# An attention set-up on one core: inputs split piece by piece, and scratch written later

## The chip, the cores and the metric

The kernel runs on one core of one Trainium2 chip. The metric is the device time of one execution in microseconds (us). The core has TensorE (matmul), VectorE, ScalarE, GpSimd and SyncE, each with its own instruction stream; they meet through semaphores. DMA transfers are issued by SyncE (its queue is called the queue below) and by GpSimd (the gathers by index), and share 16 DMA engines.

## The reference, cut to what matters

Eight sequences of 128 tokens and width 512 pass through four residual blocks:

```python
x = x + ffn0(attention(x, Wq, Wk, Wv, Wo, k_cache, v_cache, pages, lengths))
x = x + lora1(sign1(x))
x = x + experts2(adapter2(x))
x = x + experts_lora3(gated3(x))
# attention, per sequence: 32 query heads, 8 key heads, head size 128,
q, k = rope(rmsnorm(x @ Wq.T)), rope(rmsnorm(x @ Wk.T));  v = x @ Wv.T
k_all, v_all = concat(k_cache[pages], k), concat(v_cache[pages], v)   # 512 + 128 keys
out = softmax(mask(q @ k_all.T / sqrt(128))) @ v_all @ Wo.T
```

The change lies in what precedes the attention, and in where the first `x` of the residual is loaded.

## The kernel before, in words

`attention` runs 64 steps, key head by key head and within it sequence by sequence (step t: head t // 8, sequence t % 8). Products are made in a three-part form: every operand is split into a high part (ScalarE, a copy to a rounded type, helper `hi`, L415) and a low part (VectorE, operand minus high part, helper `lo`, L555), and TensorE adds high x high, high x low and low x high.

The steps are software-pipelined in cycles c from -2 to 65 (`CYCLES`). In a cycle TensorE does, in this order and interleaved: the output product of step c-2 (L327), the transposes of the probabilities and the value product of step c-1 (L308, L314), the scores of step c (L301), the transposes of the gathered keys (L377) and of the new K and Q (L391, L395) of step c+1, and the Q, then K/V products of step c+2 (L292, `project`). Q of step c+2 goes through an `x_pk` packet (x, high and low part, 512 KB) that the queue brings from `x_scr` in DRAM. Every engine's order is written out by hand, cycle by cycle; nothing is planned by a scheduler.

- ScalarE, late in each cycle: high part of the values, then the high part of the weight piece of step c+10 (`piece`, 320 KB, 8 pieces make up a head's weights), output, new K, Q, and last the squares of Q of step c+2. Each waits for its turn in this order.
- VectorE in each cycle: rope of step c+1 (L560 to L562, with `tab`), output sum (L594), for each head the low part of the turned probabilities and the row minimum of the scores (L577), low part of the transposed keys, the scaling of the probabilities (L609), low parts of values, output, new K, Q, weight piece.
- GpSimd: the root of the squares, both halves of the rope's end (L270, L273), four gathers of keys of step c+2 and four of values of step c+1 (L257).
- SyncE in each cycle: the tables of step c+3 (`packet_tab`, 256 KB from `tab_scr`), the mask of step c+2 (`packet_mask`), weight piece c+12, x packet c+4.

Ahead of the cycles lies the set-up, which is one chain. The queue loads all of x transposed (L174, 2 MB, into the probability buffer), lengths, page numbers (L179, four loads whose elements are single 4-byte words) and three rows. VectorE waits for all of these, splits x into `x_stage` (L491, L493), makes the gather indices (L496 to L500), mask and angles (to L531). SyncE then loads the first head's weights (L188, 2.6 MB, into the same probability buffer) and writes the split x to `x_scr` (L189, 4 MB). ScalarE makes sine and cosine (L409, L410), VectorE multiplies them into the tables, in the buffer `y` (L538 to L544), which go to `tab_scr` (L193); then VectorE splits the first weights (L547, L549), and fills `y` with zeros (L552), as the head sums are added up there. Pieces 8 and 9, x packets 0 and 1 (after `x_scr` has landed), tables and masks 0 and 1 (after `tab_scr`) come last in the queue (L196 to L205).

The middle part (`middle`) begins after a barrier. It loads the residual x into `xs` (L718, two parts, and L730, six), GpSimd adds a bias row to it (L761), and VectorE adds each first product (L998). Its first product needs `w_int` (L715), turned into floats by ScalarE (L888); `w_sc` follows behind the last part of xs.

## Time and profile before

| | us |
|---|---|
| median of 3 runs | 1949.58 (1947.63 to 1952.54) |
| the profiled execution | 1947.76, its span 1946.0 |
| TensorE busy (matmul) | 1780.4, 91% of the span |
| VectorE, ScalarE, GpSimd busy | 1252.8, 876.8, 842.8 |

The span runs from the first to the last instruction that the profile shows. The attention fills it to about 1191, `middle` starts there. PE is TensorE, PEld its weight loads, DVE VectorE, ACT ScalarE, POOL GpSimd, SP SyncE. "Idle before" is the time an engine stood still ahead of an instruction, with what it waited for.

### The profile page before, as it was taken

The page shows a single profiled execution, that of the slowest core. Times are in us where ns is not written, and L with a number is a line of the kernel's source. Part 1 is how long each engine was busy: PE and PEld are TensorE (multiplying, and loading weights), DVE is VectorE, ACT ScalarE, POOL GpSimd, SP SyncE. Part 2 cuts the span into 40 slices and gives each one's busy share as a digit, 9 for nine tenths or more (in the row PEclk, how much of TensorE's full clock was granted, in tenths as well). Part 3 has the DMA queues.
Part 4 walks back from the last instruction along what each step waited for, and adds up shares of the span by engine and source line. Part 5 has one row for each costly group of instructions (what it writes and reads, how often), then busy time and mean ns, then how long its engine had stood idle before and what let it go on. Part 6 is the DMA issues. An engine that isn't in the chain of part 4 may idle for free. (4 is left out here: it accounts for less than half of the span.)

```text
span 1946.0 us, 27255 instructions
## 1 busy us (share of the span) xinstructions
PE 1780.4 (91%) x9657; PEld 1528.1 (79%) x9657; DVE 1252.8 (64%) x2478; ACT 876.8 (45%) x2183; POOL 842.8 (43%) x831
## 2 busy tenths in 40 slices
PE   0499999999999999999999996997899967998998
PEld 0488888888888888888888884785788855876886
DVE  3688888888888888888888874654434335322322
ACT  0366666666666666666666552533100004322321
POOL 1487777777777777777777742200000002000000
PEclk9999999999999999999999998999599978997998
DMA  4633333333333333333332303612201030210210
...
DMA packets 72437, 192.54 MB, mean 99 GB/s; under 512 B 19152, under 2 KB 19664, under 8 KB 68224
## 3 DMA queue, kind: packets, MB, share of 16 engines
...
q14 instruction: 51, 0.42, 0.1%
...
## 5 line engine op out<-in xcount | busy, mean ns | idle before, releaser
L292 PE MATMUL att_ps<-att_w,att_x_pk 128*128 128x512 f32 (+1 forms) x1536 | 300.9, 345 | 68.0 <-DMA att_x_pk<-x_scr 65.8
L415 ACT ACTIVATE att_pt<-att_ps 128x512 fp32r<-128x512 f32 x320 | 191.8, 600 | 306.3 <-PE att_ps L308 306.1
L292 PEld LDWEIGHTS att_ps<-att_w,att_x_pk 128*128 128x128 f32 x1536 | 237.0, 191 | 95.5 <-issue 68.1
L555 DVE TENSOR_TENSOR att_pt<-att_ps,att_pt 128x512 fp32r<-128x512 f32 x320 | 220.9, 691 | 132.3 <-ACT att_pt L415 132.2
L257 POOL DMA_INDIRECT att_v_raw<-in_v_cache,att_idx_all x256 | 265.5, 1037 | 77.9 <-issue 77.9
L257 POOL DMA_INDIRECT att_k_raw<-in_k_cache,att_idx_all x256 | 251.4, 982 | 102.9 <-issue 68.8
L301 PE MATMUL att_ps<-att_kt,att_qt 128*128 128x320 f32 x1536 | 287.0, 322 | 1.5 <-DVE att_low L577 0.9
L314 PE MATMUL att_ps<-att_pt,att_v 128*128 128x512 f32 x960 | 279.8, 399 | 3.4 <-DVE att_pt L555 3.4
L301 PEld LDWEIGHTS att_ps<-att_kt,att_qt 128*128 128x128 f32 x1536 | 226.3, 189 | 2.3 <-DVE att_low L577 1.1
L432 ACT ACTIVATE att_prob<-att_prob,att_low 128x640 f32<-128x640 f32 x256 | 210.9, 824 | 19.5 <-DVE att_low L577 19.5
L577 DVE CUSTOM_DVE_ANT_0 att_prob<-att_ps,att_mask 128x640 f32<-128x640 f32 x256 | 208.3, 814 | 0.5 <-PE att_ps L301 0.5
L327 PE MATMUL att_ps<-att_w,att_ot 128*128 128x512 f32 x768 | 193.2, 401 | 7.4 <-DVE att_ot L555 7.4
L308 PE MATMUL att_ps<-ident,att_prob 128*128 128x128 f32 x1280 | 191.4, 272 | 0.2 <-DVE att_qt L555 0.2
L308 PEld LDWEIGHTS att_ps<-ident,att_prob 128*128 128x128 f32 x1280 | 158.8, 140 | 35.2 <-issue 0.4
L314 PEld LDWEIGHTS att_ps<-att_pt,att_v 128*128 128x128 f32 x960 | 167.3, 188 | 23.2 <-DVE att_pt L555 3.3
L1128 PE MATMUL moe_ps<-moe_we,moe_ct 128*128 (+1 forms) x768 | 176.2, 392 | 0.3 <-DVE moe_logit L1189 0.3
L327 PEld LDWEIGHTS att_ps<-att_w,att_ot 128*128 128x128 f32 x768 | 141.8, 191 | 36.6 <-DVE att_ot L555 8.7
L1128 PEld LDWEIGHTS moe_ps<-moe_we,moe_ct 128*128 128x128 f32 x768 | 145.4, 189 | 30.7 <-DVE moe_logit L1189 0.3
L609 DVE TENSOR_SCALAR att_prob<-att_prob,att_inv 128x640 f32<-128x640 f32 x256 | 137.1, 598 | 2.3
L1554 PE MATMUL glu_ps<-glu_xt,glu_w_gu 128*128 x480 | 122.9, 406 | 16.4 <-DVE glu_w_b L1674 16.1
L1554 PEld LDWEIGHTS glu_ps<-glu_xt,glu_w_gu 128*128 128x128 f32 x480 | 92.8, 194 | 40.1 <-issue 18.1
L1212 DVE SCALAR_TENSOR_TENSOR xs<-moe_ps,moe_weight,xs 128x512 f32<-128x512 f32 x64 | 48.0, 750 | 110.0 <-PE moe_ps L1128 110.0
...
## 6 DMA issues: line engine op xcount, KB each, us to landing
...
att_mask<-mask_scr SPq DMA_DIRECT2D x64, 320.0 KB, 3.4
att_w_raw<-in_w_all SPq DMA_DIRECT2D x56, 320.0 KB, 2.9
...
```

The lines of the kernel that those rows point to most:

```text
L257: pool.indirect_dma_start(out=raw[:, t % 2, k, :], out_offset=None, in_=rows, in_offset=bass.IndirectOffsetOnAxis(ap=idx_all[:, t, k:k + 1 ...
L292: mm = pe.matmul(ps[:, out:out + n], x_pk[:, t % 2, a, k, :], weights(t, b, col + k * n, n), start=(i == 0 and k == 0), stop=(i == 2 and k ...
L301: mm = pe.matmul(ps[:, base + half * 512:base + half * 512 + HALF_KEYS], qt[:, a, h * P:(h + 1) * P], kt[:, b, keys], start=(i == 0), stop ...
L308: mm = pe.transpose(ps[:, out + h * P:out + (h + 1) * P], prob[:, t % 2, h, k * P:(k + 1) * P], ident[:, :])
L314: mm = pe.matmul(ps[:, PS_O:PS_O + REP * P], v[:, t % 2, a, k, :], pt[:, k % 2, b, :], start=(k == 0 and i == 0), stop=(k == KB - 1 and i ...
L327: mm = pe.matmul(ps[:, PS_O:PS_O + D_MODEL], ot[:, a, h * P:(h + 1) * P], weights(c - 2, b, WO0 + h * D_MODEL, D_MODEL), start=(i == 0 and ...
L415: act.activation(out, src, ACT.Copy).then_inc(done, 1)
L432: act.activation(prob[:, c % 2, h, :], prob[:, c % 2, h, :], ACT.Exp, bias=low[:, c % 2, h:h + 1], scale=-1.0, accum_out=total[:, c % 2, h ...
L555: dve.tensor_tensor(out, src, high.bitcast(F32), ALU.subtract).then_inc(done, 1)
L577: dve.tensor_tensor_reduce(out=prob[:, c % 2, h, :].rearrange("p (a k) -> p a k", a=2), in0=score_banks(h), in1=mask[:, c % 2, :].rearrang ...
L1128: mm = pe.matmul(ps[:, b * 512:(b + 1) * 512], ct[:, b, a, c * P:(c + 1) * P], rhs, start=(i == 0 and c == 0), stop=(i == 2 and c == CH - 1))
L1554: pe.matmul(out, w, xt[:, b, c, bass.ds(h * HALF, HALF)], start=(q == 0 and c == 0), stop=False)
```

## The change

- The inputs of the set-up have semaphores of their own, and the small loads go first; the page numbers come as one load of a row to all partitions, and VectorE picks each quarter's words in four casts.
- x comes in eight parts and the first weights in eight pieces. ScalarE makes each high part, VectorE each low part. x goes into `xs` (now allocated ahead of the attention), the weights as before into the probability buffer. The split x of sequences 0 and 1 is written straight into the packets `x_pk`; that of 2 to 7 into buffers that the loop uses only later (`pt`, `ot`, `v`, `w`), and from there to `x_scr`, block by block, with waits in ScalarE's stream ahead of the first reuse.
- The low parts of x 2 to 7 and of weights 5 to 7 stand in cycle -1 of VectorE, behind the rope of step 0.
- GpSimd makes the K half of the tables, VectorE the Q half; tables 0 and 1 are copied on VectorE into `tab` instead of being read back.
- The residual is loaded into `xs` at the end of the set-up, in one load of 2 MB, and `middle` no longer loads it.
- `y` is not zeroed; the first head's outputs are copied into it.
- The keys of step 0 are gathered ahead of GpSimd's half of the tables.

```diff
+    def x_split(b):
+
+        if b < 2:
+            return x_pk[:, b, :, :, :].rearrange("p a c n -> p a (c n)")
+        if b < 4:
+            return pt[:, b - 2, :, :]
+        if b == 4:
+            return ot[:, :, :]
+        if b == 5:
+            return v[:, 1, :, 0:CH, :].rearrange("p a c n -> p a (c n)")
+        return w[:, 1, :, b * PIECE:b * PIECE + D_MODEL]
...
+    def make_tables(eng, i, col):
...
+        half = P // 2
+        sin = flat(ra).rearrange("p (b n) -> p b n", b=NB)
+        cos = flat(rb).rearrange("p (b n) -> p b n", b=NB)
+        w1 = w_raw[:, 0, col:col + half].rearrange("p (a n) -> p a n", a=1).to_broadcast([P, NB, half])
+        w2 = w_raw[:, 0, col + half:col + P].rearrange("p (a n) -> p a n", a=1).to_broadcast([P, NB, half])
+        eng.tensor_tensor(tables[:, :, i, 0:half], cos, w1, ALU.mult).then_inc(tab_part, 1)
+        eng.tensor_tensor(tables[:, :, i, half:P], cos, w2, ALU.mult).then_inc(tab_part, 1)
+        eng.tensor_tensor(tables[:, :, i + 1, 0:half], sin, w2, ALU.mult).then_inc(tab_part, 1)
+        eng.tensor_tensor(tables[:, :, i + 1, half:P], sin, w1, ALU.mult).then_inc(tab_part, 1)
...
-        sp.dma_start(x_raw, io["xT"]).then_inc(load, 16)
-        sp.dma_start(len_i[:, :], io["lens"].rearrange("(a b) -> a b", a=1).to_broadcast([P, NB])).then_inc(load, 16)
-        sp.dma_start(len_col[:, 0:1], io["lens"].rearrange("(b a) -> b a", a=1)).then_inc(load, 16)
-        with nc.allow_non_contiguous_dma(reason="page numbers, a few words"):
-            for r in range(P // PSIZE):
-                sp.dma_start(table_sb[r * PSIZE:(r + 1) * PSIZE, :, :],
-                             io["block_table"].rearrange("b (k r) -> r b k", r=P // PSIZE)[r:r + 1].to_broadcast(
-                                 [PSIZE, NB, KBC])).then_inc(load, 16)
...
-        sp.wait_ge(x_split, 2)
-        sp.dma_start(w0_raw.rearrange("p (n c) -> p n c", n=NB), io["w_all"][0:NB].rearrange("n p c -> p n c")).then_inc(first_w, 16)
-        sp.dma_start(x_scr.rearrange("b p n -> p b n"), x_stage.rearrange("p b a n -> p b (a n)").bitcast(F32)).then_inc(scr_x, 16)
+        sp.dma_start(table_sb[:, :, :].rearrange("p b n -> p (b n)"),
+                     io["block_table"].rearrange("(a b) n -> a (b n)", a=1).to_broadcast([P, NB * NPP])).then_inc(page_in, 16)
+        sp.dma_start(len_i[:, :], io["lens"].rearrange("(a b) -> a b", a=1).to_broadcast([P, NB])).then_inc(len_in, 16)
...
+        def x_part(b):
+            sp.dma_start(x_raw[:, b * D_MODEL:(b + 1) * D_MODEL], io["xT"][:, b * D_MODEL:(b + 1) * D_MODEL]).then_inc(x_in[b], 16)
+
+        def first_piece(n):
+            sp.dma_start(w0_raw[:, n * PIECE:(n + 1) * PIECE], io["w_all"][n]).then_inc(first_w[n], 16)
+
+        x_part(0)
+        for n in range(5):
+            first_piece(n)
+        x_part(1)
+        for n in range(5, NB):
+            first_piece(n)
+        for b in range(2, NB):
+            x_part(b)
...
         sp.wait_ge(mask_done, 2)
         sp.dma_start(mask_scr, sq[0:NB, :, :].rearrange("p a b -> p (a b)")).then_inc(scr_mask, 16)
         sp.wait_ge(tab_done, 4)
         sp.dma_start(tab_scr.rearrange("b p n -> p b n"), tables.rearrange("p b f n -> p b (f n)")).then_inc(scr_tab, 16)
...
+        for b in range(2):
+            sp.dma_start(x_scr[b].rearrange("p (a n) -> p a n", a=2), x_split(b).bitcast(F32)).then_inc(scr_x[b], 16)
         piece(NB)
         piece(NB + 1)
-        sp.wait_ge(scr_x, 16)
-        for t in range(2):
-            packet(t)
-        sp.wait_ge(scr_tab, 16)
         sp.wait_ge(scr_mask, 16)
         for t in range(2):
-            packet_tab(t)
             packet_mask(t)
+        for b in range(2, NB):
+            sp.wait_ge(x_lo, b + 1)
+            sp.dma_start(x_scr[b].rearrange("p (a n) -> p a n", a=2), x_split(b).bitcast(F32)).then_inc(scr_x[b], 16)
+        sp.dma_start(xs[:, :], io["x"]).then_inc(res_in, 16)
 
         for c in CYCLES:
             if is_step(c + 1) and is_step(c + 3):
                 sp.wait_ge(dve_rq, c + 2)
+                if c < 0:
+                    sp.wait_ge(scr_tab, 16)
                 packet_tab(c + 3)
             if is_step(c) and is_step(c + 2):
                 sp.wait_ge(dve_low, 4 * c + REP)
...
                 piece(c + AHEAD + 2)
             if is_step(c + 4):
                 sp.wait_ge(pe_kv, c + 3)
+                if c + 4 < NB + 2:
+                    sp.wait_ge(scr_x[(c + 4) % NB], 16)
+                if c < 0:
+                    sp.wait_ge(scr_x[c + 2], 16)
                 packet(c + 4)
+        sp.wait_ge(res_in, 16)
 
 
...
 
         pool.wait_ge(idx_sem, HK)
+        gather(k_rows, k_raw, 0, k_land)
+        pool.wait_ge(norm_in, 48)
+        pool.wait_ge(act_pre, 2)
+        make_tables(pool, 0, P)
         for c in CYCLES:
             if is_step(c + 1):
                 pool.wait_ge(act_sq, c + 2)
@@ -272,7 +314,7 @@
                 pool.wait_ge(pool_sum, c + 2)
                 pool.tensor_tensor(rc[:, :, :], rc[:, :, :], rinv[:, 0:REP + 1].unsqueeze(2).to_broadcast([P, REP + 1, P]),
                                    ALU.mult).then_inc(pool_rope, 1)
-            if is_step(c + 2):
+            if is_step(c + 2) and c + 2 > 0:
                 need(pool, pe_kt, c + 1)
                 gather(k_rows, k_raw, c + 2, k_land)
             if is_step(c + 1):
...
-        pe.wait_ge(w0_split, 2)
         pe.wait_ge(pool_pre, 5 + P // PSIZE)
 
...
             if proj:
-                pe.wait_ge(x_land[c % 2], landed(c + 2))
+                if c < 0:
+                    pe.wait_ge(x_lo, c + 3)
+                    pe.wait_ge(w0_lo, 4)
+                else:
+                    pe.wait_ge(x_land[c % 2], landed(c))
                 need(pe, dve_rq, c + 2)
                 if (c + 2) % NB == 0 and c + 2 >= NB:
                     pe.wait_ge(dve_w, split_of(c + 2 + 4))
@@ -399,20 +446,38 @@
...
+                if c < 0:
+                    pe.wait_ge(w0_lo, 5)
...
+        def hi(out, src, done):
+            act.activation(out, src, ACT.Copy).then_inc(done, 1)
+
+        def x_high(b):
+            act.wait_ge(x_in[b], 16)
+            hi(x_split(b)[:, 0, :], x_raw[:, b * D_MODEL:(b + 1) * D_MODEL], x_hi)
+
+        def first_high(n):
+            act.wait_ge(first_w[n], 16)
+            hi(piece_cols(n, 0), w0_raw[:, n * PIECE:(n + 1) * PIECE], w0_hi)
+
+        x_high(0)
+        for n in range(3):
+            first_high(n)
         act.wait_ge(angles, 1)
         act.activation(flat(ra), flat(ra), ACT.Sin).then_inc(act_pre, 1)
         act.activation(flat(rb), flat(rb), ACT.Sin).then_inc(act_pre, 1)
-        act.wait_ge(w0_split, 2)
-        act.wait_ge(scr_mask, 16)
-
-        def hi(out, src, done):
-            act.activation(out, src, ACT.Copy).then_inc(done, 1)
+        for n in range(3, 5):
+            first_high(n)
+        x_high(1)
+        for n in range(5, NB):
+            first_high(n)
+        for b in range(2, NB):
+            x_high(b)
...
@@ -424,6 +489,8 @@
             def turned(k):
                 if pv:
                     act.wait_ge(pe_t, t * KB + k + 1)
+                    if t == 0 and k < 2:
+                        act.wait_ge(scr_x[2 + k], 16)
                     hi(pt[:, k % 2, 0, :], ps[:, PS_RING[k % 2]:PS_RING[k % 2] + REP * P], act_t)
...
                 hi(v[:, c % 2, 0, :, :], v_raw[:, c % 2, :, :], act_v)
             if is_step(c + AHEAD):
                 act.wait_ge(w_land[c % 2], landed(c + AHEAD) - landed(NB) + 16)
-                if c == -2:
-                    act.wait_ge(scr_x, 16)
+                if c + AHEAD in (NB + 6, NB + 7):
+                    act.wait_ge(scr_x[c + AHEAD - NB], 16)
                 hi(piece_cols(c + AHEAD, 0), w_raw[:, c % 2, :], act_w)
             if pv:
                 act.wait_ge(pe_o, t + 1)
+                if t == 0:
+                    act.wait_ge(scr_x[4], 16)
...
+        x_low(0)
+        for n in range(5):
+            first_low(n)
+        x_low(1)
         dve.wait_ge(act_pre, 2)
-        sin = flat(ra).rearrange("p (b n) -> p b n", b=NB)
-        cos = flat(rb).rearrange("p (b n) -> p b n", b=NB)
-        for i, col in ((0, P), (2, 2 * P)):
...
+        make_tables(dve, 2, 2 * P)
         dve.wait_ge(tab_part, 8)
         for i in (1, 3):
             dve.tensor_scalar(tables[:, :, i, 0:half], tables[:, :, i, 0:half], -1.0, None, ALU.mult).then_inc(tab_done, 2)
-
-        dve.wait_ge(first_w, 16)
-        dve.tensor_copy(w[:, 0, 0, :], w0_raw).then_inc(w0_split, 1)
-        dve.wait_ge(w0_split, 1)
-        dve.tensor_tensor(w[:, 0, 1, :], w0_raw, w[:, 0, 0, :].bitcast(F32), ALU.subtract).then_inc(w0_split, 1)
-        dve.wait_ge(scr_tab, 16)
-        dve.wait_ge(scr_mask, 16)
-        dve.memset(y[:, :], 0.0).then_inc(y_zero, 1)
-
-        def lo(out, src, high, done):
-            dve.tensor_tensor(out, src, high.bitcast(F32), ALU.subtract).then_inc(done, 1)
+        dve.wait_ge(tab_done, 4)
+        for b in range(2):
+            link(dve.tensor_copy(tab[:, b, :, :], tables[:, b, :, :]))
...
             if turn:
-                dve.wait_ge(tab_land[(c + 1) % 2], landed(c + 1))
+                if c >= 1:
+                    dve.wait_ge(tab_land[(c + 1) % 2], landed(c - 1))
                 need(dve, pool_sum, c + 1)
                 dve.wait_ge(act_vn, c + 2)
                 rope(c + 1, 0, 0, 1, ps[:, PS_K:PS_K + P].rearrange("p (h d) -> p h d", h=1)).then_inc(dve_rk, 1)
                 dve.wait_ge(act_sq, c + 2)
                 rope(c + 1, 1, 2, REP, ps[:, PS_Q:PS_Q + REP * P].rearrange("p (h d) -> p h d", h=REP)).then_inc(dve_rq, 1)
+            if c == -1:
+                for b in range(2, 4):
+                    x_low(b)
+                for n in range(5, NB):
+                    first_low(n)
+                for b in range(4, NB):
+                    x_low(b)
             if is_step(c - 2):
                 dve.wait_ge(pe_wo, c - 1)
                 if c - 2 >= NB:
                     dve.wait_ge(dve_y, c - 2 - NB + 1)
                 cols = y[:, (c - 2) % NB * D_MODEL:((c - 2) % NB + 1) * D_MODEL]
-                dve.tensor_tensor(cols, cols, ps[:, PS_O:PS_O + D_MODEL], ALU.add).then_inc(dve_y, 1)
+                if c - 2 < NB:
+                    dve.wait_ge(scr_tab, 16)
+                    dve.tensor_copy(cols, ps[:, PS_O:PS_O + D_MODEL]).then_inc(dve_y, 1)
+                else:
+                    dve.tensor_tensor(cols, cols, ps[:, PS_O:PS_O + D_MODEL], ALU.add).then_inc(dve_y, 1)
...
             sp.dma_start(dst, io[name].rearrange("(a n) -> a n", a=1).to_broadcast([dst.shape[0], io[name].shape[0]])).then_inc(small_land, 16)
         sp.dma_start(m_raw[:, 0, :], io["w_int"]).then_inc(m_land[0], 16)
         row(rows[:, 1, :], "bias0")
-        for b in range(2):
-            sp.dma_start(cols(xs, b), cols(io["x"], b)).then_inc(x_land[b % 2], 16)
         sp.dma_start(gate[:, :, :], io["gate1"].rearrange("(a b) n -> a b n", a=1).to_broadcast([P, NB, LORAS1])).then_inc(gate_land, 16)
         row(rows[:, 0, :], "scale0")
         row(rows[:, 2, :], "bias1c")
@@ -725,9 +802,6 @@
         sp.dma_start(was_raw[:, :, :].rearrange("p c r -> p (c r)"), io["w_as1"]).then_inc(small_land, 16)
         sp.dma_start(bs_raw[SLOTS * RANK1:P, :], io["w_bs1"]).then_inc(small_land, 16)
         sp.dma_start(l_raw[:, 0, :], io["w_a1"]).then_inc(l_land[0], 16)
-        for b in range(2, NB):
-            sp.wait_ge(x_land[b % 2], 16 * (b // 2))
-            sp.dma_start(cols(xs, b), cols(io["x"], b)).then_inc(x_land[b % 2], 16)
         sp.dma_start(l_raw[:, 1, :], io["w_sc"]).then_inc(l_land[1], 16)
         sp.dma_start(m_raw[:, 1, :], io["mask"][0]).then_inc(m_land[1], 16)
         sp.wait_ge(pe_at, CH)
@@ -757,7 +831,6 @@
         pool.wait_ge(pool_lane, 1)
         pool.wait_ge(pool_gcol, CH)
         for b in range(NB):
-            pool.wait_ge(x_land[b % 2], 16 * (b // 2 + 1))
             pool.tensor_tensor(cols(xs, b), cols(xs, b), rows[:, 1, :], ALU.add).then_inc(pool_x0, 1)
         pool.tensor_copy(ids_f[:, :], ids[:, :]).then_inc(pool_ids, 1)
         pool.wait_ge(pool_ids, 1)
```

## Rows read from the trace of the kernel before

**Rows 1.** Busy time per stretch: start:end, length, then busy us (count) per engine, clock, DMA share, GB/s.
```profile
0.00:100.00 100.00, 26.68 (x146) 22.26 (x147) 54.35 (x88) 19.71 (x60) 28.27 (x39) 1.00 0.54 184
200.00:300.00 100.00, 100.00 (x610) 88.68 (x609) 83.97 (x180) 64.27 (x180) 72.57 (x71) 1.00 0.37 115
```

**Rows 2.** Waits in the first 110 us: total us, times, longest.
```profile
PE att_ps L292 <- DMA att_x_pk<-x_scr: 65.8, 1, 65.8
```

**Rows 3.** SyncE's queue in order of time: start, us, engine, line, what.
```profile
2.08 11.34 SPq L179 DMA_DIRECT2D att_table_sb<-in_block_table  x4
...
35.69 0.38 SPq L188 DMA_DIRECT2D att_prob<-in_w_all  x1
36.12 0.58 SPq L189 DMA_DIRECT2D x_scr<-att_w  x1
```

**Rows 4.** VectorE and ScalarE in the set-up, in order of time.
```profile
35.58 0.17 DVE L496 CAST att_rb<-att_table_sb 128x32 f32<-128x32 int32 x1
...
44.66 0.43 DVE L531 TENSOR_SCALAR att_ra<-att_ra 128x512 f32<-128x512 f32 x1
...
45.66 0.61 ACT L410 ACTIVATE att_rb<-att_rb 128x512 f32<-128x512 f32 x1
...
51.31 0.76 DVE L544 TENSOR_SCALAR y<-y 128x512 f32<-128x512 f32 x2
...
54.84 5.49 DVE L549 TENSOR_TENSOR att_w<-att_prob,att_w 128x5120 fp32r<-128x5120 f32 x1
```

**Rows 5.** DMA: two stretches, ScalarE's first piece, the page's median landing of pieces.
```profile
30.00:40.00 10.00, 0.00 (x0) 0.00 (x0) 9.52 (x21) 0.00 (x0) 2.21 (x2) 1.00 0.30 92
50.00:60.00 10.00, 0.00 (x0) 0.00 (x0) 9.86 (x6) 0.00 (x0) 0.00 (x0) 1.00 1.03 404
...
63.67 0.74 ACT L415 ACTIVATE att_w<-att_w_raw 128x640 fp32r<-128x640 f32 x1 [17.40 <-DMA att_w_raw<-in_w_all]
...
att_w_raw<-in_w_all SPq DMA_DIRECT2D x56, 320.0 KB, 2.9
```

**Rows 6.** The ramp, from the first squares to the first transposed probabilities.
```profile
70.90 0.28 ACT L418 ACTIVATE att_sq<-att_ps 128x128 f32<-128x128 f32 x1 [6.50 <-PE att_ps L292]
...
74.38 0.41 DVE L562 TENSOR_TENSOR att_rb<-att_ps,att_tab 128x256 f32<-128x256 f32 x1
...
80.07 1.15 PE L301 MATMUL att_ps<-att_kt,att_qt 128*128 128x320 f32 x6
...
86.95 3.01 PE L292 MATMUL att_ps<-att_w,att_x_pk 128*128 128x512 f32 x12
...
92.65 0.30 PE L391 MATMUL att_ps<-ident,att_rc 128*128 128x128 f32 x1 [2.69 <-POOL att_rc L273]
...
95.00 0.63 PE L308 MATMUL att_ps<-ident,att_prob 128*128 128x128 f32 x4 [0.19 <-DVE att_qt L555]
```

**Rows 7.** VectorE's scalings of steps 0 and 1, GpSimd beside, and GpSimd's bias additions.
```profile
89.09 4.23 DVE L609 TENSOR_SCALAR att_prob<-att_prob,att_inv 128x640 f32<-128x640 f32 x4
89.37 1.67 POOL L270 TENSOR_TENSOR att_rc<-att_ra,att_rb 128x640 f32<-128x640 f32 x1
...
106.33 2.55 DVE L609 TENSOR_SCALAR att_prob<-att_prob,att_inv 128x640 f32<-128x640 f32 x4
...
L761 POOL TENSOR_TENSOR xs<-xs,mid_rows x8: 1272/1369/2263, 1205.2 to 1216.4; 128x512 f32<-128x512 f32 x8
```

**Rows 8.** TensorE after a pause, and a stretch with its granted clock.
```profile
1172.55 4.60 PE L327 MATMUL att_ps<-att_w,att_ot 128*128 128x512 f32 x12 [2.64 <-DVE att_ot L555]
...
1200.00:1205.00 5.00, 4.02 (x11) 3.16 (x12) 2.03 (x5) 2.38 (x3) 0.89 (x4) 0.50 0.75 204
```

**Rows 9.** The middle part's start.
```profile
1201.27 11.62 SPq L730 DMA_DIRECT2D xs<-in_x  x6
...
1220.67 1.91 ACT L888 ACTIVATE mid_wc<-mid_l_raw 128x2048 fp32r<-128x2048 f32 x1 [7.08 <-DMA mid_l_raw<-in_w_sc]
...
1210.00:1240.00 30.00, 26.97 (x156) 22.63 (x154) 25.16 (x38) 16.50 (x26) 13.68 (x13) 1.00 0.78 280
```

64 lines of the change are left out of this document (35 added, 29 removed).

## The prediction

> **What bounds the kernel now.** Busy time by stretch comes first [rows 1]: between 200 and 1100 us TensorE is busy in every microsecond, so the 64 attention steps run at its pace, and the change alters nothing in a steady step but queue traffic. In the first 100 us it is busy for 26.7. The waits of that stretch say why [rows 2]: TensorE's first matmul starts at 65.8, released by the packet `att_x_pk` read from `x_scr`. Then SyncE's queue in order of time [rows 3] gives three lumps: the four page-table loads take 11.34 us of issue alone; the first weights go out at 35.69 and the 4 MB `x_scr` write at 36.12; tables and packets stand behind it, and ScalarE gets piece 8, issued behind the tables, only at 63.67 [rows 5]. After the attention, the middle part loads the residual again from the queue and TensorE is idle 3.0 us between 1210 and 1240 [rows 9].
>
> The first two steps of the ramp [rows 6] are the ruler: TensorE is in its full rhythm from the transposes of step 0's probabilities at 95.00. The gain in attention is 95.0 minus the new time of that same instruction. Because the loop is bound by TensorE, a shift there should stay whole to the end.
>
> **The change part by part, as a clock from 0** (the numbered paragraphs are called parts below).
>
> 1. Small loads. The 4-byte page loads (four DMAs, 11.34 us of issue) become one broadcast of 512 bytes a partition, issued first at 0.75. The trace has no such load; the nearest are 320 KB pieces, 2.9 us to landing [rows 5]. Ends: 1.5 and 5 us; I take 2.5, landing at 3.3. Then VectorE's set-up: from the cast at 35.58 to the end of the last clip at 45.09 it took 9.5 us [rows 4]; three more quarter casts add 0.6. Angles at 13.4, both sines 1.2 us later, 14.6. Hidden beside it: 4.7 MB of x parts and first weight pieces (2.1 + 2.6). At 0.365 MB a us (part 3) they take some 13 us; the first x and five pieces, 1.9 MB, are in at about 11. ScalarE's high parts of x 0 and weights 0 to 2 fit before the sines.
>
> 2. VectorE between angles and tables: low parts of x 0 and 1 and of weights 0 to 4. The whole subtraction took 5.49 us for 5120 columns [rows 4], 0.69 for 640 and 0.55 for 512; with a start of 0.06 each 0.75 and 0.6: 3.75 + 1.2. Eight table products filled the 5.0 us from 46.27 to 51.31, where the two sign flips begin and take 0.76 [rows 4], so its half is 4 x 0.6. Together 8.1, so 21.5 if nothing disturbs. GpSimd makes the other four (1.37 us median for such a shape, up to 2.26 [rows 7]) at the same time, from 14.6. What that costs is not in the trace of before; its ends are 0 and 4 x 1.3 = 5.2 us. The nearest rows: four scalings took 4.23 us while GpSimd ran its rope (from 89.37, both operations, until just before 92.65: some 3.1 us) and 2.55 a step later, 1.7 more for 3.1 [rows 6, 7]. The same share of GpSimd's 5.3 is 3.0. Tables done at 24.5. GpSimd's half therefore saves next to nothing (2.4 us off VectorE, 3.0 on).
> The Trainium skill, "SBUF — State Buffer", section "Who interferes with whom", says that a VectorE operation with two SBUF inputs and a GpSimd operation that reads SBUF exclude each other for the whole instruction. The rows show lengthened operations on both sides but not a full block; by the rule alone the term would be 5.2 here, and the forecast 2.2 us later.
>
> 3. First product. TensorE needs low parts of x 0 and weights 0 to 3, so Q of step 0 runs at about 18 and K/V at 20 to 23, hidden. But ScalarE's squares of it stand in program order behind the high part of piece 8, and SyncE issues piece 8 only behind the tables (2.10 MB) and two x blocks (1.05 MB). Queue rate: flow began 2.0 us after the issue at 35.69 (0.92 MB had moved by 40.0, 2.3 us at the 404 GB/s of a full stretch), and first weights 2.62, `x_scr` 4.19, gather 0.26, tables 2.10 and piece 0.33 = 9.50 MB were in at 63.67: 0.365 MB a us [rows 3, 5]. So piece 8 lands at 24.5 + 2.0 + 3.48/0.365 = 36.0. That is the new wait at the head of everything: behind it on ScalarE wait squares, K/V evictions, and through them rope, GpSimd, TensorE.
>
> 4. From piece 8: its high part 0.74 [rows 5]; then from the first square at 70.90 to the rope's end at 74.79 3.9 us, 0.3 of it a wait for the K/V product that is now done [rows 6]. Rope of step 0 ends at 36.0 + 4.3 = 40.3; before, at 74.8.
>
> 5. The late splits: low parts of x 2 to 7 and weights 5 to 7 stand right behind the rope on VectorE, 6 x 0.6 + 3 x 0.75 = 5.9, and in front of the low parts of K transposed, K new and Q transposed, which TensorE needs for scores. GpSimd's two rope operations (some 3 us) run beside them; by the share of part 2 they add 1.5. VectorE is through at 47.7, scores of step 0 begin after another 1.6, at 49.3 (before: 80.07 [rows 6]; earlier by 30.8).
>
> 6. The queue again. Packet 2 (x of step 2, for the Q product that began 6.9 us after the scores, at 86.95 [rows 6]) is issued behind x blocks 4 to 7, the whole residual and piece 10. Block 4 goes out at 40.3 + 4.1 + 1.5 = 45.9, flow from 47.9; blocks 2.10, residual 2.10, gathers that share the engines 0.52, piece 0.33, packet 0.52 = 5.57 MB, 15.3 us: it lands at 63.2. TensorE would want it at 49.3 + 6.9 = 56.2. A stall of 7.0, of which the residual's early load makes 5.7. GpSimd's wait of 2.7 us in this step [rows 6] is absorbed in it.
>
> 7. Clock. After a pause of 2.64 us at 1170 twelve matmuls took 4.60 us, where the twelve of 86.95 took 3.01; in the 5 us from 1200, where TensorE took up work again in the middle part, the granted clock was 0.50, the lower of the two levels (1.2 GHz), and 5 us of work at it lose 2.5 [rows 6, 8]. Of the ends 0 (no fall) and 2.5 I take 2.5, as the pause of part 6 is the longer one. The first pause, 23 to 40, costs Q of step 1, which lies beside the late splits: nothing.
> New time of the ruler: 63.2 + 3.0 + 2.5 + 2.3 (turn, K/V product, 92.65 to 95.00) = 71.0. Gain 24.0.
>
> 8. Small: the memset of y goes, inside the ruler; eight additions into y become copies of the same size on VectorE, nothing, hidden beside TensorE (VectorE is busy 84 of 100 us in the steady stretch [rows 1]); if that cover were gone, under 0.7 us each either way. The end wait for the residual is met a thousand us earlier, nothing.
>
> 9. Middle part: eight `xs` loads go (2.1 MB, the last six over 11.62 us of SyncE's time) [rows 9]. The first product still waits for `w_int`, which was ahead of them, so the start gains between 0 and 1. Later, the `w_sc` cast, whose load stood behind the xs loads, waited until 1220.67, and its low part fell into VectorE's fullest stretch. TensorE's idle time there [rows 9] bounds it. Ends 0 and 4, I take 2.
>
> Sum: 24 + 2 = 26 off the profiled execution's 1947.8 (its span of 1946.0 and 1.8 around it, which stay) gives 1921.8. The median of the runs is 1949.6, 1.8 above the profiled execution, so the same gain gives 1923.6; I say 1923.
>
> **Rivals.**
>
> A, the queue and the shared engines cost little. For: 404 GB/s between 50 and 60 us [rows 5]. Then tables are done at 21.5, piece 8 lands at 21.5 + 2 + 8.6 = 32.1, rope ends at 36.4, packet 2 lands at 40.5 + 2 + 5.57/0.404 = 56.3, and the clock doesn't fall: ruler at 56.3 + 3.0 + 2.3 = 61.6, gain 33, with 3 in the middle 36: 1913. Against: up to its landings the same queue averaged 0.365. Chance 0.2.
>
> B, everything in the queue and on VectorE goes the worse way: full blocks (2.2 more in part 2, 1.3 in part 5), small load landing 2 us later, tables and blocks at 0.32 MB a us (1.4 and 2.1 more): gain 26 - 9 = 17, 1933. Chance 0.17.
>
> C, slower. The new ramp leaves GpSimd and VectorE in a phase where GpSimd's rope meets VectorE's scalings, as in step 0 of before: 4.23 instead of 2.55, with TensorE waiting 2.69 us [rows 6, 7]. If each of some 62 steps kept such a wait, the price passes the gain of 26 from 0.42 us a step; at 1 us it is 1949.6 - 26 + 62 = 1986. Against: the ramp of before started in that phase and lost it in one step. Chance 0.03.
>
> D, no change: the early start is given back because something other than TensorE sets the steady step. Against: 100.00 of 100 us busy. 1949. Chance 0.02.
>
> Forecast 0.58 with its own range 1917 to 1930. A measurement of this kernel tells about 0.3% (6 us) from no change. Faster: forecast, A and B, 0.95; same 0.02; slower 0.03. The range reaches into A and B: 1911 to 1932.
>
> **What would show it.** TensorE's first matmul near 18 instead of 65.8, then a gap to about 40. ScalarE's longest wait for `att_w_raw` from `in_w_all`, ending near 36 (part 3). VectorE's nine subtractions between rope and K's low part, 6 to 8 us (part 5). A second TensorE pause of some 7 us ended by the DMA of `att_x_pk`, near 63, with a granted clock of 0.5 behind it (parts 6, 7). GpSimd's table operations above 1.4 us and VectorE's above 0.7 (part 2). In the middle, `w_sc` no longer waited for. I am wrong if packet 2 isn't waited for (then A), or if ScalarE's squares don't wait for piece 8, or if TensorE has gaps between 200 and 1100 us.

## The result, and the profile after

The changed kernel takes 1928.7 us (median of 4 runs, 1927.3 to 1929.6), against 1951.1 for the kernel before in the same comparison (1947.6 to 1952.8): a ratio of 0.9887, 95% interval 0.987 to 0.9904. The gain is 22.4 us, where the prediction's sum said 26. The time lies inside the range and inside the likeliest case's own range, 5.7 us later than the 1923 forecast: 3.6 of it is gain that did not come, 1.5 is that the kernel before measured 1951.1 here and not 1949.6, and 0.6 is the prediction's rounding of 1923.6 to 1923.

The profiled executions show less: 1947.8 before and 1929.6 after, 18.2 apart, because the profiled execution of before lies at the fast end of its runs and that of after is the slowest of its four. The ruler of the prediction, the first transposes of probabilities, avoids most of that: it moved from 95.00 [rows 6] to 73.78, by 21.2 us.

The first fence is the timeline of the changed kernel, all engines in one order of time (start, duration, engine, line, what; in brackets the idle time ahead and what ended it). Of this and of the later timelines only the rows that bear on the text are shown.

```profile
0.75 0.40 SPq L198 DMA_DIRECT2D att_table_sb<-in_block_table  x1
...
4.06 0.15 DVE L572 CAST att_tok<-att_row 128x1 f32<-128x1 int32 x1 [4.06 <-DMA att_table_sb<-in_block_table]
...
14.73 6.99 DVE L559 TENSOR_TENSOR att_w<-att_prob,att_w 128x640 fp32r<-128x640 f32 x5
15.55 1.86 POOL L187 TENSOR_TENSOR y<-att_rb,att_w_raw 128x512 f32<-128x512 f32 x1 [4.02 <-ACT att_rb L473]
20.04 5.87 PE L333 MATMUL att_ps<-att_w,att_x_pk 128*128 128x512 f32 x24 [20.04 <-DVE att_w L559]
...
26.70 0.38 SPq L236 DMA_DIRECT2D tab_scr<-y  x1
27.13 1.81 SPq L238 DMA_DIRECT2D x_scr<-att_x_pk  x2
28.98 2.55 SPq L222 DMA_DIRECT2D att_w_raw<-in_w_all  x2
...
37.97 0.74 ACT L458 ACTIVATE att_w<-att_w_raw 128x640 fp32r<-128x640 f32 x1 [15.73 <-DMA att_w_raw<-in_w_all]
38.62 0.26 ACT L483 ACTIVATE att_sq<-att_ps 128x128 f32<-128x128 f32 x1
...
41.60 0.41 DVE L630 TENSOR_TENSOR att_rb<-att_ps,att_tab 128x256 f32<-128x256 f32 x1
41.93 2.64 DVE L559 TENSOR_TENSOR att_pt<-xs,att_pt 128x512 fp32r<-128x512 f32 x2
44.49 3.35 DVE L559 TENSOR_TENSOR att_w<-att_prob,att_w 128x640 fp32r<-128x640 f32 x3
48.47 0.32 SPq L246 DMA_DIRECT2D x_scr<-att_ot  x1
51.64 1.42 SPq L247 DMA_DIRECT2D xs<-in_x  x1
51.73 2.34 PE L342 MATMUL att_ps<-att_kt,att_qt 128*128 128x320 f32 x12 [2.37 <-DVE att_qt L559]
54.50 0.63 SPq L225 DMA_DIRECT2D att_x_pk<-x_scr  x1
66.82 4.91 PE L333 MATMUL att_ps<-att_w,att_x_pk 128*128 128x512 f32 x12 [9.42 <-DMA att_x_pk<-x_scr]
73.78 0.63 PE L349 MATMUL att_ps<-ident,att_prob 128*128 128x128 f32 x4
```

Two engines tell the story. VectorE's set-up starts at 4.06 and not at 35.58 [rows 4], and TensorE's first product at 20.04 and not at 65.8 [rows 2]: 45.8 us earlier. At the ruler 21.2 are left. The other 24.5 were given back on the way. From the first product to the first squares it now takes 18.6 us, before 5.1 [rows 2, 6]: 13.5 are lost there, where ScalarE stands 15.73 us in front of piece 8, which SyncE issued at 28.98 behind the tables and two x blocks. From the squares to the scores it takes 13.1 us, before 9.2: 3.9 for the late low parts on VectorE. From the scores to the ruler it takes 22.05 us, before 14.93: 7.1, where TensorE stands 9.42 us in front of packet 2, which SyncE issued at 54.50 behind x blocks 4 to 7, the whole residual and piece 10.

The next view is of stretches (start:end, length, busy us and count per engine, granted clock, DMA share, GB/s). While ScalarE waits for piece 8 and TensorE for packet 2 the DMA engines are 1.03 and 0.98 busy and move 357 and 362 GB/s, so both waits are for bytes, not for a forgotten release. The product that follows the second pause runs in a stretch whose granted clock is 0.59, near the lower level of 1.2 GHz. In the steady stretch TensorE has no gap, as before [rows 1].

```profile
29.00:38.00 9.00, 0.00 (x0) 0.00 (x0) 0.00 (x0) 0.03 (x1) 0.00 (x0) 0.55 1.03 357
...
56.00:67.00 11.00, 1.58 (x12) 1.34 (x11) 5.51 (x11) 4.30 (x9) 9.31 (x10) 0.71 0.98 362
...
66.00:72.00 6.00, 5.18 (x16) 4.13 (x17) 0.25 (x1) 0.16 (x2) 3.85 (x4) 0.59 0.87 313
200.00:300.00 100.00, 100.00 (x608) 88.66 (x607) 84.24 (x183) 62.34 (x175) 70.99 (x71) 1.00 0.38 118
```

The middle part, in the timeline of after:

```profile
1173.35 0.33 SPq L794 DMA_DIRECT2D mid_m_raw<-in_w_int  x1
...
1180.29 3.63 PE L874 MATMUL mid_ps<-mid_wk,mid_at 128*128 128x512 f32 x8 [3.29 <-ACT mid_wk L961]
...
1189.73 3.02 PE L885 MATMUL mid_ps<-ident,mid_l_raw 128*128 128x128 f32 x16 [3.54 <-DMA mid_l_raw<-in_w_a]
...
1196.62 1.91 ACT L961 ACTIVATE mid_wc<-mid_l_raw 128x2048 fp32r<-128x2048 f32 x1
...
1214.73 3.02 PE L874 MATMUL mid_ps<-mid_wc,mid_at 128*128 128x512 f32 x12
```

And the same points in the timeline of before:

```profile
1191.92 0.33 SPq L715 DMA_DIRECT2D mid_m_raw<-in_w_int  x1
...
1200.98 3.75 PE L801 MATMUL mid_ps<-mid_wk,mid_at 128*128 128x512 f32 x8 [5.86 <-ACT mid_wk L888]
1208.27 1.97 PE L812 MATMUL mid_ps<-ident,mid_l_raw 128*128 128x128 f32 x16
...
1233.80 3.02 PE L801 MATMUL mid_ps<-mid_wc,mid_at 128*128 128x512 f32 x12
```

`w_sc` is no longer waited for: its cast at 1196.62 has no bracket, where before it had waited 7.08 us [rows 9]. Yet from the issue of `w_int` to the first product with `wc` there are 41.4 us, before 41.9. The transposes of `w_a` show why: they start 16.4 us after the start of this part in both kernels (1189.73 - 1173.35 and 1208.27 - 1191.92). Before, the first product began 9.1 us after the start and TensorE reached `w_a` as it came in; now it begins 6.9 us after the start, and TensorE then waits 3.54 us for `w_a`.

### The profile page after: what moved, and what is told of

Same layout as the page of the kernel before. It is cut to its first block and busy times, and to the rows that moved or that the text cites. A ratio compares the mean times of both kernels' runs of the same rounds, so it can differ in the third digit from the quotient of the medians.

```text
span 1927.8 us, 27317 instructions
## 1 busy us (share of the span) xinstructions
PE 1787.3 (93%) x9657; PEld 1534.9 (80%) x9657; DVE 1250.8 (65%) x2490; ACT 887.4 (46%) x2200; POOL 846.8 (44%) x835
## 3 DMA queue, kind: packets, MB, share of 16 engines
q1 hardware_dynamic: 50576, 144.50, 21.7%
## 5 line engine op out<-in xcount | busy, mean ns | idle before, releaser
L295 POOL DMA_INDIRECT att_v_raw<-in_v_cache,att_idx_all x256 | 261.6, 1022 | 77.9 <-issue 77.9
L1627 PE MATMUL glu_ps<-glu_xt,glu_w_gu 128*128 x480 | 122.3, 404 | 16.8 <-DVE glu_w_b L1747 16.5
```

Of the source, the lines that this page charges most:

```text
L295: pool.indirect_dma_start(out=raw[:, t % 2, k, :], out_offset=None, in_=rows, in_offset=bass.IndirectOffsetOnAxis(ap=idx_all[:, t, k:k + 1 ...
L1627: pe.matmul(out, w, xt[:, b, c, bass.ds(h * HALF, HALF)], start=(q == 0 and c == 0), stop=False)
```

## The experiments

In each, the ruler is the start of the first transposes of probabilities. All are edits of the changed kernel except the first, which is an edit of the kernel before. Medians are of 4 runs (6 for e10), ratios are to the kernel before in the same comparison.

| kernel | median us | ratio, 95% | ruler |
|---|---|---|---|
| before | 1951.1 | | 95.00 |
| after | 1928.7 | 0.9887 (0.987 to 0.9904) | 73.78 |
| e1 page row only | 1932.2 | 0.9916 (0.9889 to 0.9943) | 77.37 |
| e2 residual late | 1921.0 | 0.9853 (0.9825 to 0.9882) | 67.11 |
| e3 tables on VectorE | 1927.2 | 0.9878 (0.9847 to 0.9908) | 70.94 |
| e4 pieces first | 1921.0 | 0.9861 (0.9832 to 0.9891) | 66.99 |
| e5 clock held | 1926.5 | 0.9878 (0.986 to 0.9896) | 71.48 |
| e6 splits behind | 1934.3 | 0.9908 (0.9884 to 0.9931) | 79.92 |
| e7 middle spaced | 1928.6 | 0.9893 (0.9874 to 0.9912) | 74.05 |
| e8 = e2 + e3 + e4 | 1914.7 | 0.9813 (0.9795 to 0.9831) | 59.34 |
| e9 packet 2 first | 1911.2 | 0.9800 (0.9784 to 0.9816) | 57.69 |
| e10 words again | 1945.5 | 0.9974 (0.9961 to 0.9988) | 93.04 |
| e11 splits in step 1 | 1914.7 | 0.9818 (0.9801 to 0.9834) | 53.89 |
| e12 piece 10 first | 1911.1 | 0.9807 (0.9785 to 0.9828) | 54.76 |

Take from the time of each profiled execution its ruler: what is left is 1852.8 us before, 1855.8 after, and between 1852.6 and 1857.6 in the others, e11 apart. So one execution differs from another by some 5 us behind the ruler, while e7, which has the changed kernel's ramp as it is, has its ruler within 0.3 us of it, and a shift of the ruler is the better measure of an edit to the ramp than the difference of two profiled times.

### e1: the page load alone

```
- four loads of page numbers, 4 bytes a descriptor
+ sp.dma_start(table_sb[...], io["block_table"] ... .to_broadcast([P, NB * NPP]))
- dve.tensor_copy(tf, table_sb[:, :, :])
+ for q in range(P // PSIZE):
+     dve.tensor_copy(tf[part, :, :], table_sb[part, ...][:, :, :, q])
```

> The kernel before with one edit: page numbers loaded as one row to all partitions, quarters picked by four casts. Theory: most of the change's 22 us is the 4-byte load that held the queue and VectorE until 28.9; VectorE then starts when x (2 MB) has landed, near 10, all that follows shifts by 19 us: about 1932. Rival: the gain comes from the piecewise chain and the skipped read-backs, and the next thing in the set-up (weights, x_scr) takes the page load's place: above 1943.

Measured: 1932.2 us, ruler at 77.37. This one edit to the kernel before brings 18.3 of the 22.4 us. Its timeline (VectorE's first large cast, TensorE's first product):

```profile
10.99 2.29 DVE L487 CAST att_w<-att_prob 128x4096 fp32r<-128x4096 f32 x1 [10.99 <-DMA att_w_raw<-in_q_norm]
...
47.61 7.08 PE L288 MATMUL att_ps<-att_w,att_x_pk 128*128 128x512 f32 x24 [47.61 <-DMA att_x_pk<-x_scr]
```

TensorE starts at 47.61, 27.6 us later than in the changed kernel, and is only 3.6 us later at the ruler. Splitting the set-up, the staging in tiles, the tables on two engines and the early residual together are worth those 3.6 us: medians of 1932.2 (1931.3 to 1933.7) and 1928.7 (1927.3 to 1929.6), from two comparisons whose intervals of the ratio overlap a little.

### e10: the words again, all else as changed

The edit, cut; one cast takes the place of the four, too.

```
- sp.dma_start(table_sb[...], ... .to_broadcast([P, NB * NPP])).then_inc(page_in, 16)
+ for r in range(P // PSIZE):
+     sp.dma_start(table_sb[r * PSIZE:(r + 1) * PSIZE, :, :], ... .to_broadcast([PSIZE, NB, KBC])).then_inc(page_in, 16)
```

> The changed kernel with the page numbers loaded again as four loads of 4-byte words, first in the queue; all else as changed. Theory (the single words were the cost, and the set-up is one chain behind them): VectorE's first cast begins near 20 instead of 4, everything follows, 1945 to 1950, about the kernel before. Rival (split by input, the rest runs around the slow load): under 1940.

Measured: 1945.5 us, 16.8 over the changed kernel, ruler at 93.04. The timeline:

```profile
0.74 8.54 SPq L200 DMA_DIRECT2D att_table_sb<-in_block_table  x4
9.33 4.63 SPq L203 DMA_DIRECT2D att_len_i<-in_lens  x1
...
23.04 0.15 DVE L575 CAST att_tok<-att_row 128x1 f32<-128x1 int32 x1 [23.04 <-DMA att_table_sb<-in_block_table]
```

Four loads of 1024 words, 4 KB each, land 19 us after the row of 64 KB did (23.04 against 4.06), and hold even the next issue on SyncE: the load of the lengths takes 4.63 us there, where it took 0.42. The ruler moves by 19.3. It is not the bytes: in the first 23 us of this run the DMA engines are 0.11 busy and move 6 GB/s. From both sides, then, the page load carries the change; all the rest of it, without the page load, is worth 5.1 us (1945.5 against 1950.6 for the kernel before in this comparison, ratio 0.9974, 0.9961 to 0.9988).

The Trainium skill, "DMA: Bandwidth & Descriptors", section "Rules for kernel authors", says that a last dimension that is not contiguous becomes one descriptor per element, and advises to make it contiguous. The traces agree: the page of e10 counts 54592 packets in the hardware queue (q1) and that of the changed kernel 50576, 4016 fewer, where 4096 words stand against 128 rows; and the row brings four times the bytes of the words and is there 19 us earlier.

### e2: the residual late

```
-        sp.dma_start(xs[:, :], io["x"]).then_inc(res_in, 16)
...
             if is_step(c + 4): ... packet(c + 4)
+            if c == 12:
+                sp.dma_start(xs[:, :], io["x"]).then_inc(res_in, 16)
```

> The changed kernel, residual load issued in cycle 12 of the loop instead of ahead of it. Theory (the queue ahead of packet 2 holds TensorE): the packet lands 5 to 6 us earlier, near 61 instead of 66.7, the pause of 9.4 us shrinks to about 4, the first transposes come 5 us earlier: about 1924. Rival (the pause is set by the x blocks and the x_scr read-back, the residual shares the engines without delaying): 1928, pause unchanged.

Measured: 1921.0 us, 7.6 less than the changed kernel; ruler 6.7 earlier. TensorE in its timeline:

```profile
60.47 4.59 PE L334 MATMUL att_ps<-att_w,att_x_pk 128*128 128x512 f32 x12 [3.11 <-DMA att_x_pk<-x_scr]
```

The pause shrinks from 9.42 to 3.11 us: 6.3 us for the 2.1 MB that no longer stand ahead. Nothing reads the residual before the middle part. The early load saved its eight issues there and was paid for in the one place where the queue sets the end.

### e4: pieces 8 and 9 ahead of the tables

```
         sp.wait_ge(tab_done, 4)
+        piece(NB)
+        piece(NB + 1)
         sp.dma_start(tab_scr ...)
         for b in range(2): sp.dma_start(x_scr[b] ...)
-        piece(NB)
-        piece(NB + 1)
```

> The changed kernel with weight pieces 8 and 9 issued ahead of the tables' write and the first two x blocks. Theory (ScalarE's squares stand behind piece 8): ScalarE's wait ends near 30 instead of 38, rope of step 0 ends near 34, and as all that follows on VectorE and in the queue moves with it, 6 to 8 us less in total: 1921 to 1923. Rival (the queue's bytes ahead of packet 2 set the end): scores are earlier, the packet lands at about the same time, 1927 to 1929.

Measured: 1921.0 us, ruler at 66.99, 6.8 earlier. Its timeline:

```profile
29.79 0.74 ACT L458 ACTIVATE att_w<-att_w_raw 128x640 fp32r<-128x640 f32 x1 [7.56 <-DMA att_w_raw<-in_w_all]
...
59.17 5.49 PE L333 MATMUL att_ps<-att_w,att_x_pk 128*128 128x512 f32 x12 [9.39 <-DMA att_x_pk<-x_scr]
```

ScalarE gets piece 8 at 29.79 and not at 37.97, 8.2 us earlier, and 6.8 to 7.6 of it reach the end. The pause ahead of packet 2 stays at 9.39: this wait and that of e2 stand one behind the other, so their gains should add.

### e3: all tables on VectorE

```
-        make_tables(pool, 0, P)
...
+        make_tables(dve, 0, P)
         make_tables(dve, 2, 2 * P)
```

> The changed kernel with all eight table products on VectorE, none on GpSimd. Theory (the two engines exclude each other; nine VectorE operations of 6 us took 11.6): VectorE does 2.4 us more work but loses the 5 us of blocking, tables done near 24 instead of 26.7, total 2 to 3 us less, 1926. Rival (halving the tables pays as meant): tables done 2.4 us later, 1931.

Measured: 1927.2 us (its runs, 1921.5 to 1928.5, overlap those of the changed kernel), ruler at 70.94, 2.8 earlier. VectorE in its timeline, the same five low parts and the two sign flips that end the tables:

```profile
14.67 3.76 DVE L556 TENSOR_TENSOR att_w<-att_prob,att_w 128x640 fp32r<-128x640 f32 x5
...
23.96 0.76 DVE L618 TENSOR_SCALAR y<-y 128x512 f32<-128x512 f32 x2
```

Five subtractions take 3.76 us alone and 6.99 beside GpSimd's products; with the two of x they make 4.9 and 9.2, a loss of 4.3 us. GpSimd's products take 1.86 us where such an operation took 1.37 before [rows 7]. Tables are done at 24.7 without GpSimd's help and at 26.7 with it: the helper costs 2 us. In time alone this run can't tell 1.5 us from nothing; the two traces can.

The Trainium skill, "SBUF — State Buffer", section "Who interferes with whom", says that a VectorE instruction with two SBUF inputs contends with a GpSimd instruction that reads SBUF, for a pair of ports that is an exclusive lock. From 15.55 to 23.32 the two engines needed 7.8 us. By full exclusion it would be 3.5 of VectorE's work and 4 x 1.37 of GpSimd's, 9.0; without any contention 5.5. The measurement lies two thirds of the way to the rule. The prediction took 3.0 from the rows for a loss of 4.3; its rows were of scalings [rows 7], which read one tile and a column of factors, and these subtractions read two tiles.

### e5: TensorE kept busy in the pause

```
+                    if c == 0:
+                        for _i in range(80):
+                            pe.transpose(ps[:, PS_O:PS_O + P], ident[:, :], ident[:, :])
                     pe.wait_ge(x_land[c % 2], landed(c))
```

> The changed kernel with 80 transposes of the identity into a PSUM bank that is free in cycle 0, ahead of TensorE's wait for packet 2, so that TensorE works through most of the pause. Nothing of the computation is left out. Theory (the pause costs the granted clock): Q of step 2 runs at the upper level, 3.0 us instead of 4.91, first transposes 1.9 us earlier: 1926.8. Rival (the long time of these twelve matmuls has another cause, as the queue's traffic): 4.9 us stay, 1928.7 or more.

Measured: 1926.5 us, 2.2 less, ruler 2.3 earlier. TensorE in its timeline, and then the view of stretches with its granted clock:

```profile
57.62 8.90 PE L429 MATMUL att_ps<-ident 128*128 128x128 f32 x80
66.40 3.03 PE L333 MATMUL att_ps<-att_w,att_x_pk 128*128 128x512 f32 x12
```

```profile
66.00:72.00 6.00, 5.92 (x39) 5.08 (x38) 1.65 (x3) 2.27 (x13) 3.78 (x4) 1.00 0.70 252
```

The idle work costs nothing here and takes away the price of the lower clock: the twelve matmuls take 3.03 us at clock 1.00, and 4.91 in the changed kernel at 0.59.

### e6: the late splits behind Q's low part

The edit, condensed.

```
-            if c == -1: x_low(2..3); first_low(5..7); x_low(4..7)      (ahead of the low parts of K and Q)
...
                 lo(qt[:, 1, :], ..., dve_qt)
+            if c == -1: x_low(2..3); first_low(5..7); x_low(4..7)
```

> The changed kernel with the nine late low parts moved behind the low parts of K and Q in the same cycle of VectorE. Theory (packet 2 sets the end, not the scores): scores of step 0 begin 5 to 6 us earlier, x blocks 2 to 7 leave about 2 to 5 us later, packet 2 lands as much later: 1930 to 1933, slower in spite of the earlier scores. Rival (the late splits in front of the scores are what costs): 1923.

Measured: 1934.3 us, 5.6 more, ruler at 79.92. In its timeline:

```profile
49.37 1.28 DVE L559 TENSOR_TENSOR att_pt<-xs,att_pt 128x512 fp32r<-128x512 f32 x2
49.51 1.14 PE L342 MATMUL att_ps<-att_kt,att_qt 128*128 128x320 f32 x6
...
53.48 0.32 SPq L246 DMA_DIRECT2D x_scr<-att_ot  x1
53.98 1.33 DVE L559 TENSOR_TENSOR att_w<-xs,att_w 128x512 fp32r<-128x512 f32 x2
...
56.56 5.14 PE L342 MATMUL att_ps<-att_kt,att_qt 128*128 128x320 f32 x18 [5.91 <-DVE att_rb L630]
...
72.03 5.49 PE L333 MATMUL att_ps<-att_w,att_x_pk 128*128 128x512 f32 x12 [9.89 <-DMA att_x_pk<-x_scr]
```

The nine low parts stand on the path from rope to scores, and it looked as if moving them off it should help. The scores begin only 2.2 us earlier, at 49.51, while the fourth x block leaves 5.0 us later (53.48, before the edit 48.47), and packet 2 behind it: TensorE gets it at 72.03 and not at 66.82. What binds is the queue behind these splits. That the scores gain so little has a cause of its own: GpSimd's rope is through at 45.0, but TensorE is in the Q product of step 1 until 47.4, which takes 5.44 us after a pause of 15.61, where twelve such matmuls took 3.01 before [rows 6]. The run also gives the price of GpSimd beside the splits: without the rope next to them the nine take 5.9 us (49.37 to 55.31), in the changed kernel with it 8.3 (41.93 to 50.28).

### e7: the middle part's loads spaced

```
+        sp.wait_ge(l_land[0], 16)
         sp.dma_start(l_raw[:, 1, :], io["w_sc"]).then_inc(l_land[1], 16)
```

> The changed kernel with a wait of SyncE for the w_a load's landing ahead of w_sc and the first mask in the middle part. Theory (the loads behind w_a share the engines with it and with the small rows; in the changed kernel w_a takes over 9 us and TensorE waits 3.5 us for it): w_a lands some 3 us earlier, TensorE's wait goes to under 1, total 2 to 3 us less, 1926. Rival (loads are served in the order of issue, w_a has its time from what stands ahead of it): no change in w_a's landing, 1928.7.

Measured: 1928.6 us, no change. `w_a` in its timeline:

```profile
1170.35 0.33 SPq L794 DMA_DIRECT2D mid_m_raw<-in_w_int  x1
...
1186.28 1.97 PE L886 MATMUL mid_ps<-ident,mid_l_raw 128*128 128x128 f32 x16 [2.81 <-DMA mid_l_raw<-in_w_a]
```

With nothing of `w_sc` and the mask in flight, `w_a` is there 15.9 us after the start of the part instead of 16.4. Over all traces of the changed middle part its transposes start 15.5 to 17.0 us after the start without the spacing and 14.6 to 15.9 with it (e7, e9, e11, e12). So these loads may hold `w_a` up by some 1 us, not by the 3 of the theory, and the time of e7 doesn't show even that. What stands ahead of it in the queue is left as a cause; that was not tried, and it stays open.

### e8: the three edits together

> The changed kernel with late residual, pieces 8 and 9 first, and all tables on VectorE, together. Theory (a chain: tables done, piece 8, rope, late splits, packet 2): first transposes at 73.8 - 6.8 (pieces) - 2.8 (tables) - 5.5 (residual) = 58.7, 1913.5. Rival (once the first two are in, the pause is covered by other waits and the three don't add): 1917 or more.

Measured: 1914.7 us, ruler at 59.34. Alone the three moved the ruler by 6.7, 2.8 and 6.8, 16.3 in sum; together they move it by 14.4. Of the second pause 3.29 us remain:

```profile
52.17 5.12 PE L331 MATMUL att_ps<-att_w,att_x_pk 128*128 128x512 f32 x12 [3.29 <-DMA att_x_pk<-x_scr]
```

### e9: e8 and e7, with packet 2 ahead of x blocks 4 to 7

```
+        block_out(2); block_out(3)
+        sp.wait_ge(pe_kv, 1); sp.wait_ge(scr_x[2], 16); sp.wait_ge(scr_x[0], 16)
+        packet(2)
+        for b in range(4, NB): block_out(b)
```

> The kernel of e8 with packet 2 issued right behind x blocks 2 and 3, ahead of blocks 4 to 7, and with the spacing of e7 in the middle part. Theory (what is left of the pause, 3.3 us, is the wait for packet 2 behind other blocks, and the low clock of its Q product follows from that pause): the packet lands near 42, Q of step 2 begins with no wait near 48.5 instead of 52.2 and takes 3.0 instead of 5.1, then GpSimd's rope ends the next wait: 3 to 5 us less than e8, 1910 to 1912. Rival (GpSimd's rope of step 1 already ends about where the packet lands): under 2 us less.

Measured: 1911.2 us (1910.4 to 1914.3), 3.5 less than e8 (1912.4 to 1915.4). In its timeline:

```profile
47.71 3.06 PE L340 MATMUL att_ps<-att_w,att_x_pk 128*128 128x512 f32 x12 [0.18 <-DMA att_x_pk<-x_scr]
55.44 0.74 ACT L465 ACTIVATE att_w<-att_w_raw 128x640 fp32r<-128x640 f32 x1 [2.63 <-DMA att_w_raw<-in_w_all]
57.69 1.09 PE L356 MATMUL att_ps<-ident,att_prob 128*128 128x128 f32 x4 [4.86 <-DVE att_qt L566]
```

The product of step 2 starts at 47.71, 19.1 us earlier than in the changed kernel, and now at the upper clock. Only 1.6 us of the 4.5 us gained over e8 reach the ruler, because the next wait appears: ScalarE stands 2.67 us in front of the gathered values and then 2.63 us in front of piece 10, and the low part of Q behind it. About as much again lies in the middle part, where the spacing came in with this run: from the issue of `w_int` to the first product with `wc` the trace has 40.1 us, that of e8 41.8.

### e11 and e12: the wait behind that

Both are edits of e9. In e11 the low parts of weights 5 to 7 and of x 4 to 7 move to the end of cycle 0, their blocks with them. In e12 piece 10 is issued ahead of packet 2.

```
e11:  -            if c == -1: ... first_low(5..7); x_low(4..7)
      +            if c == 0:  ... first_low(5..7); x_low(4..7)
e12:  +        sp.wait_ge(act_w, 1); sp.wait_ge(dve_w, 1); piece(NB + 2)
               packet(2)
```

> As e9, with low parts of weights 5 to 7 and of x 4 to 7 moved to the end of VectorE's cycle 0, behind both ropes, and x blocks 4 to 7 issued in cycle 0. Theory (with packet 2 off the queue's tail, the late splits in front of the scores are what delays step 0): scores begin 4 us earlier than in e9, 1907 to 1910. Rival (the splits only move in front of step 1's work and packet 4): the same as e9 or slower.

> The kernel of e9 with weight piece 10 issued ahead of packet 2 too. Theory (in e9 ScalarE stands 2.6 us before the high part of piece 10, which queues behind x blocks 4 to 7, and with it the high parts of new K and Q, so that TensorE waits 4.9 us for the low part of Q): that wait shrinks to about 2, of which 2.7 us are ScalarE's wait for the gathered values; 2 to 3 us less than e9, 1908 to 1909. Rival (the values gathered by GpSimd end the wait anyway): under 1 us less, 1911.

Measured: 1914.7 and 1911.1 us. Two timelines, e11 and then e12:

```profile
53.89 0.63 PE L357 MATMUL att_ps<-ident,att_prob 128*128 128x128 f32 x4 [1.17 <-DVE att_qt L567]
...
59.78 1.87 PE L350 MATMUL att_ps<-att_kt,att_qt 128*128 128x320 f32 x6 [3.95 <-DVE att_rb L639]
```

```profile
54.76 0.63 PE L359 MATMUL att_ps<-ident,att_prob 128*128 128x128 f32 x4 [2.13 <-DVE att_qt L569]
```

e11 has the earliest ruler of all, and its median is 3.6 us above that of e9 (1912.6 to 1916.3 against 1910.4 to 1914.3): the splits now stand in front of the rope of the next step, and its scores wait 3.95 us. Here the ruler no longer comes after the last wait of the ramp and says nothing. In e12 TensorE's wait for the low part of Q went from 4.86 to 2.13 us, as its theory said, and the ruler comes 2.9 us earlier than in e9; but the 2 to 3 us less did not come, the median is the same within 0.1 us. The spread behind the ruler covers that difference; whether it gains is open. e9 and e12, at 1911, are the fastest of all: 2.0% below the kernel before, 17.5 us below the changed one.

## Why the prediction was right, and where it was off

The likeliest case came, in its sign and nearly in its size; one of its steps failed and four terms were mis-sized. The steps in its own numbering:

1. Small loads. First cast 4.06 (3.3 said), angles done at 14.2 (13.4), sines at 15.4 (14.6). The 0.8 us is the landing. Held.
2. VectorE and the tables: done at 26.7, 24.5 said. This term was mis-sized: the contention with GpSimd costs 4.3 us by e3, not 3.0; the late start of part 1 is the rest of the 2.2. "Saves next to nothing" was too kind: it costs 2. (GpSimd's four products stand there as 5.2 and as 5.3; at 1.37 each they are 5.5, and the share of 1.7 in 3.1 makes 3.0 of it.)
3. Piece 8. At 37.97 (36.0), and from the tables' issue 11.3 us where 2.0 + 3.48/0.365 gave 11.5. The rate of 0.365 MB a us, read from a mixed stretch of before, was the right choice over the 404 GB/s of its best stretch: 357 GB/s while piece 8 was waited for. e4 shows that the wait is on the path.
4. From piece 8 to the end of the rope 4.0 us (4.3). Held.
5. Late splits 8.3 us (7.4), again contention with GpSimd: against the 5.9 of e6 it costs 2.4, where 1.5 was said. Scores at 51.73 (49.3).
6. Packet 2 releases TensorE at 66.82 (63.2), the pause is 9.42 (7.0), and 18.35 us passed from the issue of block 4 (17.3). The mechanism held; e2 puts the residual's share at 6.3 of the pause and 6.7 of the ruler, where 5.7 was said.
7. Clock. That the first pause costs nothing held in the order of this kernel, where the splits cover the slow Q product of step 1; with the splits out of the way, in e6, it held the scores up by some 2.4 us. After the second pause the twelve matmuls took 4.91 us against 3.03 in e5, a loss of 1.9 where 2.5 was said. Ruler at 73.78 (71.0): 21.2 us gained of the 24.0 said.
8. Steady steps: 100.00 of 100 us in both. Held. Between the ruler and the middle part the profiled executions show 1099.6 against 1096.9 us. 1.4 of it is the last output product, 4.44 us after a pause of 1.41; before, it took 3.02 after the same pause of 1.41. The other traces fall into the same two groups: where that product takes 3.0 us (before, e4, e6, e7) this stretch is 1096.3 to 1096.9 us, where it takes 4.4 to 4.6 (after, e1, e2, e3, e5, e8, e9, e10, e12) 1098.7 to 1100.2. As e1 is an edit of before, that is a matter of the execution, not of the change; where the rest of the 2.7 lies is open.
9. Middle part. This step failed: 2 us were said, 0.5 came (41.4 against 41.9; the other traces without the old xs loads have 40.1 to 41.8, e1 with them 41.8). It read the wait for `w_sc` as what TensorE's idle time hung on. Freed of it, and with the first product 2.1 us nearer to the start, TensorE ran into `w_a`, which arrives 16.4 us after the start with or without the xs loads; e7 shows that the loads behind it are not the main cause.

At the ruler the miss is 2.8 us: 2.2 in parts 1 and 2 and 0.9 in part 5, most of it contention, 1.1 in part 6's queue, less 0.2, 0.3 and 0.8 in parts 3, 4 and 7. That these 1.3 us went the other way was luck, not insight; without them the ruler would have been 4.1 off. The middle part adds 1.5, which makes 4.3; the medians give 3.6 (26 against 22.4), and the 0.7 between them is less than executions differ by behind the ruler. Of the rivals, A (piece 8 at 32, packet 2 at 56) and its 404 GB/s are refuted by rows of after, B had the right direction with too large sizes, and C and D find nothing in the steady stretch.

What the prediction did not ask is which part earns the gain. It treated the whole as one clock; e1 and e10 show that the page load alone brings 18.3, or costs 16.8 if it alone is undone, and that of all the rest 3.6 to 5.1 us are left, although TensorE's first product comes 27.6 us earlier with it. The sum was right while 17.5 us lay beside it: it had named both waits and their prices in parts 3 and 6 and had not turned them into an order that avoids them.
